# Tying each gather of a graph attention kernel to a signal of TensorE

### What does this kernel compute?

```python
Qh = (h @ WQ).reshape(N, H, D)
Kh = (h @ WK).reshape(N, H, D)
Vh = (h @ WV).reshape(N, H, D)
Eh = (edge_attr @ WE).reshape(-1, H, D)
score = jnp.einsum('ehd,ehd,ehd->eh', Kh[src], Qh[dst], Eh) * inv_sqrt_d
score = jnp.exp(jnp.clip(score, -5.0, 5.0))
msg = Vh[src] * score[:, :, None]
wV = jax.ops.segment_sum(msg, dst, num_segments=N)
Z = jax.ops.segment_sum(score, dst, num_segments=N)
h_out = wV / (Z[:, :, None] + 1e-06)
...
x = _layernorm(x + h_out)
```

### Which lines change?

Ahead of each of a group's four gathers GpSimd now waits for a signal of TensorE: edge products, sums, transposes and edge products again. How many groups back the signal lies falls from 18 (up to group 20) by one per four groups to 2 (from group 84 on); for the sums it is two more.

```diff
+NEAREST, FURTHEST, SETTLED = 2, 18, 84
...
+                behind = min(FURTHEST, NEAREST + max(0, -(-(SETTLED - g) // 4)))
                 for t in range(TILES):
+                    if t == 0 and g >= behind:
+                        pool.wait_ge(e_mm, g - behind + 1)
+                    elif t == 1 and g >= behind + 2:
+                        pool.wait_ge(sums, g - behind - 2 + 1)
+                    elif t == 2 and g >= behind:
+                        pool.wait_ge(attr_tr, g - behind + 2 + 1)
+                    elif t == 3 and g >= behind:
+                        pool.wait_ge(e_mm, g - behind + 1 + 1)
                     if g < EARLY_GROUPS:
```

### What did one profiled run look like?

How to read it: one execution, slowest core, us unless ns; L and a number is a source line. 1 busy time by engine, 2 the same in 40 slices (tenths; PEclk the granted TensorE clock), 3 DMA queues, 4 the chain that set the end, 5 groups by cost and what they waited for, 6 DMA issues and landing times.

```text
span 2097.7 us, 39244 instructions
## 1 busy us (share of the span) xinstructions
PE 1568.7 (75%) x10440; PEld 1307.7 (62%) x10441; DVE 1493.3 (71%) x3796; ACT 1339.3 (64%) x3309; POOL 1581.4 (75%) x1629
## 2 busy tenths in 40 slices
PE   7688878787766777777676778677777777777775
PEld 6576767666655666666565666566665666666564
DVE  6477778787766776776677667767766766776676
ACT  5467777777665666566666656666666666666663
POOL 7777777777777777777777777777777777777774
PEclk9889898899998888888889878988888888888887
DMA  9667666665655655565555556555655655556552
GB/s 288 205 185 232 169 175 177 174 180 171 175 160 163 168 164 162 162 169 162 162 168 164 160 156 170 167 162 161 169 161 159 170 164 158 163 164 168 163 167 78
DMA packets 281405, 356.25 MB, mean 170 GB/s; under 512 B 144640, under 2 KB 177615, under 8 KB 281186
## 3 DMA queue, kind: packets, MB, share of 16 engines
q0 software_dynamic: 76864, 209.29, 33.9%
q1 hardware_dynamic: 203746, 144.18, 25.1%
q10 hardware_dynamic: 576, 0.26, 0.0%
HBM read 337.59 MB, written 15.97 MB: 169 GB/s over the span
## 4 chain that ended last, share of the span: by engine, by line
PE 72%; issue 24%; DVE 3%; ACT 1%; DMA 1%; DVEq 0%; SPq 0%; ACTq 0%
PE psW L687 26%; PE psE L667 22%; PE psT L651 10%; PE psF L659 7%; PE psQ L677 4%; PE psE L610 1%; PE psW L619 0%; DMA q_table<-q_stage 0%; DVE kv L901 0%; DVEq L283 0%; DVE acc L1022 0%; DMA hot<-in_x_dram 0%; ACT q_stage L787 0%; ACT hot L821 0%; DVE msg L1077 0%
## 5 line engine op out<-in xcount | busy, mean ns | idle before, releaser
L536 POOL DMA_INDIRECT kv<-kv_table,src_idx x1580 | 1539.2, 974 | 481.9 <-issue 471.5
L687 PE MATMUL psW<-msg,hot 128*128 128x136 f32 x3224 | 566.5, 328 | 484.3 <-issue 477.5
L687 PEld LDWEIGHTS psW<-msg,hot 128*128 128x128 f32 x3224 | 486.7, 224 | 530.9 <-issue 517.4
L1056 DVE TENSOR_TENSOR prod<-kv,psE 128x512 f32<-128x512 f32 x403 | 276.2, 685 | 434.0 <-DMA kv<-kv_table,src_idx 229.7
L844 ACT ACTIVATE msg<-clipped 128x32 f32<-128x32 f32 x403 | 92.5, 229 | 659.6 <-DVE clipped L1072 648.8
L667 PE MATMUL psE<-w_e,attrT 128*128 128x128 f32 x3224 | 511.4, 306 | 0.5 <-DVE prod L1056 0.5
L821 ACT ACTIVATE hot<-iota,local 128x128 f32<-128x128 f32 x1612 | 508.8, 386 | 0.0
L667 PEld LDWEIGHTS psE<-w_e,attrT 128*128 128x128 f32 x3224 | 432.1, 209 | 112.0 <-issue 112.0
L1093 DVE TENSOR_TENSOR acc<-psW,acc 64x136 f32 x806 | 237.4, 295 | 88.0 <-PE psW L687 78.3
L826 ACT ACTIVATE hot<-hot,one 128x512 f32<-128x512 f32 x403 | 291.0, 722 | 13.0
L651 PE MATMUL psT<-ident,attr 128*128 128x128 f32 x1612 | 291.7, 312 | 1.4 <-ACT kv L766 0.9
(11 more groups left out here) (111 smaller groups left out, 459.0 us busy)
## 6 DMA issues: line engine op xcount, KB each, us to landing
attr<-in_edge_attr_dram SPq DMA_DIRECT2D x403, 256.0 KB
kv<-kv_table,src_idx POOLq DMA_INDIRECT x1580
q_near<-q_table SPq DMA_DIRECT2D x403, 32.0 KB
kv_table<-kv SPq DMA_DIRECT2D x12, 512.0 KB, 4.3
q_table<-q_stage SPq DMA_DIRECT2D x12, 384.0 KB, 3.3
hot<-in_x_dram SPq DMA_DIRECT2D x12, 256.0 KB, 4.8
xT<-in_x_dram SPq DMA_DIRECT2D x8, 384.0 KB
out_dram<-xT SPq DMA_DIRECT2D x45, 64.0 KB
```

The source lines that it names most:

```text
L536: nc.gpsimd.indirect_dma_start(out=kv[:, g % RINGS, t, :], out_offset=None, in_=kv_table, in_offset=bass.IndirectOffsetOnAxis(ap=src_idx[: ...
L687: last = nc.tensor.matmul(psW[:, g % 2, 0:MW], hot[:, g % HOTS, t, :], msg[:, g % MSGS, t, :], start=(t == 0), stop=(t == TILES - 1))
L1056: nc.vector.tensor_tensor(tiles, kv[:, u, :, 0:dim], psE[:, g % 2, :].rearrange("p (t d) -> p t d", d=dim), ALU.mult).then_inc(ke, 1)
```

### What were the times without the change?

| | before |
|---|---|
| median of 3 runs | 2098.69 us (2098.65 to 2102.64) |
| profiled execution, its own time | 2099.5 us |
| span of the profile | 2097.7 us |
| mean granted TensorE clock | 0.866 |
| GpSimd busy | 1581.4 us (75%) |
| TensorE matmul busy | 1568.7 us (75%) |
| VectorE busy | 1493.3 us (71%) |
| ScalarE busy | 1339.3 us (64%) |

### Did it help?

The edit cost 0.66% of the run time.

The changed kernel takes 2112.33 us (median of 10 runs, 2109.78 to 2119.07) against 2099.06 us before (10 runs, 2096.42 to 2104.87). The ratio is 1.0066 with a 95% interval of 1.0052 to 1.0079, so it is 13 us slower, 10.9 to 16.6 us by the interval. The profiled execution took 2108.63 us with a span of 2106.9 us, 9.2 us over the span before.

A forecast was written before the change was run, and what follows sets the result against it. The prediction took GpSimd, with its 1580 table gathers, to bound the kernel. It summed 2098.7 + 12 (closing distance) + 4 (later holds) - 5 (better placement) = 2110 us, range 2082 to 2130.

The forecast's parts named there:

- GpSimd bounds the kernel and a hold is lost: GpSimd's 1580 table gathers, 54.5 to 2074.3 us: last gather plus a fixed tail sets the end, so held time is lost.
- The distance shrinks faster than GpSimd's lead over TensorE, 12 us: Near group 84, about 450 us: the first gather waits for TensorE's count 83 until near 454 us, costing about 12 us once.
- Behind group 84 the waits hold gathers now and then, 4 us: Later, as at group 290: waits met with little to spare, landings of 6.9 instead of 4.3 us sometimes hold gathers; 4 us.
- The wait instructions vanish in the 0.3 us gap: Before GpSimd's table gathers: the added waits themselves should disappear in the 0.3 us of idle time already there.
- Other placement of the gathers returns 5 us: All 1580 gathers, mean 28 ns over median (44 us): waits that move starts may avoid some stretches; 5 us credited.
- The rival in which 36 us return: Signals place gathers away from whatever stretches them, 36 of 44 us return, 2075 us; faster by over 0.2% had chance 0.24.

### Why was the prediction right?

The main cause: GpSimd is never without a gather to issue, and the added waits held ten of its gathers for 11.9 us in all between 217 and 452 us, in groups 40 to 84, while the allowed distance (how many groups back the awaited signal of TensorE may lie) shrank from 18 groups to 2. With the distance reaching 2 at group 116 instead of 84 the kernel was at 1.0011 (0.9998 to 1.0024) of the time before, with it reaching 2 at group 60 at 1.0181 (1.0141 to 1.022), and with all waits behind group 87 taken away at 1.0071 (1.0044 to 1.0099), as with them at 1.0066. 2110 us was forecast and 2112.3 measured. Point by point:

- **GpSimd bounds the kernel and a hold is lost.** Shown. Before and after, the gathers run in one row with 0.3 us between them, but for the ten holds; the last starts 9.1 us later and the tail behind it is 23.4 and 23.5 us. A hold of 11.3 us at 96 us, in the kernel in which the distance reaches 2 at group 60, was still missing at the end.
- **The distance shrinks faster than GpSimd's lead over TensorE, 12 us.** 11.9 us of holds measured. It was read as one lag at group 84, from average paces; the trace shows it paid in ten pieces from group 40 on. The sum is the same because holds do not add beyond the lag: whatever was held earlier shortens the next hold, so the total is the lag at the last gather that is held. TensorE's pace of 4.3 us per group was put in without a figure for it; VectorE's stops, one per eight groups and about 34 us apart, bear it out. That 12 and 11.9 agree so closely is partly luck: the same lag, taken gather by gather from the kernel before, is 13.5 us. The pieces follow VectorE's 4.0 us stops, once per eight groups, which the average pace hides; that the stops set them is read from their places in time and not tested.
- **Behind group 84 the waits hold gathers now and then, 4 us.** This term was mis-sized: nothing was held there in the profiled execution. The waits were said to be met with little to spare, and few were: counted from the timeline of the changed kernel, behind group 84 the awaited matmuls ended 4.9 to 6.7 us ahead of their gather (medians of the four waits) and 0.47 us ahead at the least, and no gather stood idle for more than 0.32 us. The landings of 4.3 and up to 6.9 us on which the term also rested were misread: they are not those of gathers. They belong to the twelve stores that fill the table, as the page of the kernel before shows; for the gathers it gives none:

```profile
kv<-kv_table,src_idx POOLq DMA_INDIRECT x1580
kv_table<-kv SPq DMA_DIRECT2D x12, 512.0 KB, 4.3
```

  In the kernel in which the distance reaches 2 at group 116 the gathers whose landing is in the trace landed after 3.1 us in the median and 5.0 us at most. Late holds do occur in other kernels: 1.0 us in two gathers there, and 2.0 us in four where the distance reaches 2 at group 60. With the waits behind group 87 taken away the gathers' idle time was 493.9 us, against 493.7 with them.
- **The wait instructions vanish in the 0.3 us gap.** Shown: the idle time per gather is 0.3 us with the new waits as without, and with nearly all of them kept and the distance reaching 2 at group 116 the gathers' idle time was 482.9 us, against 481.9 before, of which 1.0 us is the two late holds.
- **Other placement of the gathers returns 5 us.** This was mis-sized too: busy time of the gathers went from 1539.2 to 1538.4 us. It was 1534.6, 1541.9 and 1537.6 us in the three kernels of the experiments (distance 2 at group 116, at group 60, waits behind group 87 taken away), of which the first two have nearly the same number of waits, so even the 0.8 us can't be put down to the change. The 4 us for late holds too much and the 4 us of credit too much cancelled: that the sum came out is luck in these two terms.

The rival in which 36 us return and the kernel takes 2075 us did not happen: the mean gather was 974 ns before and after.

The median moved by 13.3 us and the profiled executions by 9.1, in which the gathers also began 1.9 us earlier. Single executions spread over 8 to 9 us in either kernel; where the other 4 us arise is open, as those executions have no trace here. The interval's 10.9 to 16.6 us takes in the 11.9 us of holds.

### What carries over to other kernels?

A wait on an engine that is never idle is free only where its signal is always there first, so compare, gather by gather, when the engine gets to the wait and when the signal comes; the greatest lag is the price, paid once and kept. Done on the trace of the kernel before, this gave 13.5 us where 11.9 us of holds were measured, and 33 us where 30 were, for the limit that closed at group 60. A limit on run-ahead that is tightened over time must stay above the lead that the engine has at each moment, with room for the lumps of the slower side. Its pace alone does not decide: the limit fell by one group in four in all three kernels, held gathers for 12 and 30 us while it closed at group 84 and 60, and for nothing while it closed at group 116. Counted in the trace before, GpSimd was four groups ahead of TensorE's finished edge products at group 84 and level with them at group 110, as its gathers came up. Once the lead had run out by itself, the limit brought nothing here and held gathers for 0 to 2 us in all, so it can be left out.

### What did the runs show of the hardware?

The gathers' mean of 974 ns over their median of 946 has in the main one source. Sorting the gathers that start from 200 us on in the changed kernel by what VectorE was doing as they started, the 182 that began while it formed the messages (line 1087, both inputs in SBUF) took 1.17 us on average, and 120 of them over 1.05 us; those that began during the sums, the two score multiplications or the reduction, or beside an idle VectorE, took 0.947 us, and none was over 1.05. The 182 account for about 41 of the 44 us by which all 1580 gathers exceed 946 ns each. In the kernel before it is 188 gathers with 1.17 us on average. The timeline of the changed kernel shows three gathers and the message step ahead of them:

```profile
1198.50 0.68 DVE L1087 TENSOR_TENSOR msg<-kv,msg 128x512 f32<-128x512 f32 x1
1198.70 1.30 POOL L546 DMA_INDIRECT kv<-kv_table,src_idx  x1 [0.30 <-issue]
...
1208.19 0.68 DVE L1087 TENSOR_TENSOR msg<-kv,msg 128x512 f32<-128x512 f32 x1
1209.05 0.95 POOL L546 DMA_INDIRECT kv<-kv_table,src_idx  x1 [0.30 <-issue]
...
1212.44 0.68 DVE L1087 TENSOR_TENSOR msg<-kv,msg 128x512 f32<-128x512 f32 x1
1212.80 1.14 POOL L546 DMA_INDIRECT kv<-kv_table,src_idx  x1 [0.30 <-issue]
```

The gather that starts 0.20 us into the message step is lengthened by 0.35 us, the one that starts 0.36 us in by 0.19 us, and the one that starts after its end by nothing: it waits for most of what is left of the step. The Trainium skill says, in SBUF — State Buffer, Who interferes with whom, that a VectorE instruction with two SBUF inputs contends with a GpSimd instruction that reads SBUF, through a shared read interface, and that the order of issue decides which of the two is held. The trace agrees for a gather that starts second, by the 0.35 and 0.19 us above. The same section tells of a measurement in which a tensor-tensor operation did not hold up a DMA of GpSimd; these indirect gathers, which read their indices from SBUF, are held up by one with both inputs in SBUF, and here the measurement decides. Removing the collision was not tried; over all 1580 gathers it is worth at most 44 us (28 ns each) on the engine that bounds this kernel.

VectorE's stops of 4.0 us stand where the program reads the window numbers of the next eight groups into registers, one stop per eight groups. That this reading is their cause is argued from the place in the program and was not tested.
